# One run of value products per group in a fused attention block, with a fifth slot for the far tile

## The edit

Both parts of the value products of a group now stand behind the turning of the far unit of the same step; before, the first part stood ahead of the fourth fill. The far unit of that step would then overwrite the slot that the group's first head still holds, so the far side gets a fifth slot in `probsT`. The orders of ScalarE and VectorE are as they were.

```diff
-            TSLOTS = {FAR: HG, NEAR: HG + 2}
-            TBASE = {FAR: 0, NEAR: HG}
+            TSLOTS = {FAR: HG + 1, NEAR: HG + 2}
+            TBASE = {FAR: 0, NEAR: HG + 1}
...
                         fill(s, 2)
                         if job_after(s, EARLY_JOBS):
                             head_job(*job_after(s, EARLY_JOBS))
-                        if group_after(s):
-                            values(*group_after(s), 0)
                         fill(s, 3)
                         if job_after(s, HEAD_JOBS):
                             head_job(*job_after(s, HEAD_JOBS))
                         turn(FAR, s)
                         if group_after(s):
-                            values(*group_after(s), 1)
+                            for part in range(2):
+                                values(*group_after(s), part)
                         if job_after(s, TAIL_JOBS):
                             tail_job(*job_after(s, TAIL_JOBS))
                         if not far_tail_late(s):
                             turn_tail(FAR, s)
                         fill(s, 4)
```

## The computation

```python
att = jnp.einsum('bhqd,bhkd->bhqk', q, k) * (1.0 / math.sqrt(hd))
att = jnp.where(causal, att, -jnp.inf)
att = jax.nn.softmax(att, axis=-1)
att = att * decay_weight_matrix(T)      # zero from a distance of 512 keys on
y = jnp.einsum('bhqk,bhkd->bhqd', att, v)
```

## Baseline

| | before |
|---|---|
| time, median of 3 | 1412.49 us |
| profiled execution: its own time, span | 1414.48 us, 1412.4 us |
| ScalarE busy | 1273.7 us (90%) |
| TensorE busy | 1260.0 us (89%) |
| VectorE busy | 956.6 us (68%) |
| exponentials that keep nothing but the sum (L1071) | 768, 1162 ns each |
| exponentials into `fast_probs` (L1071) | 512, 980 ns each |
| value products (L934) | 4800, 180.3 us busy |
| clock granted to TensorE, mean of the span | 0.971 |

### Its profile

The page is one execution under the profiler, slowest core; times in us unless marked ns, Lnnn a source line. Parts: engine busy times, 40 slices in busy tenths (PEclk is TensorE's granted clock), DMA queues, the critical chain, the costliest instruction groups (busy, mean ns, idle before and its releaser), DMA issues.

```text
span 1412.4 us, 28807 instructions
## 1 busy us (share of the span) xinstructions
PE 1260.0 (89%) x11067; PEld 746.0 (53%) x11067; DVE 956.6 (68%) x2082; ACT 1273.7 (90%) x2628; POOL 194.8 (14%) x405
## 2 busy tenths in 40 slices
PE   7995489999999999999999999999999998888784
PEld 5553244555555555555555555555555554444442
DVE  3853267777777777777777777777777776655454
ACT  2544399999999999999999999999999999999991
POOL 0323000030303030111102030303020111103030
PEclk9997599999999999999999999999999999999996
DMA  4698510000010101010000001010101010000000
GB/s 149 237 296 282 150 31 11 7 18 26 20 27 20 27 20 27 20 28 20 20 19 15 26 16 27 20 27 20 28 16 28 16 28 16 17 18 12 24 4 13
DMA packets 94448, 64.62 MB, mean 46 GB/s; under 512 B 59596, under 2 KB 89571, under 8 KB 94307
## 3 DMA queue, kind: packets, MB, share of 16 engines
q1 hardware_dynamic: 94306, 62.75, 15.0%
HBM read 41.74 MB, written 20.97 MB: 44 GB/s over the span
## 4 chain that ended last, share of the span: by engine, by line
PE 35%; ACT 34%; DVE 7%; issue 6%; ACTq 0%; DVEq 0%
ACT fast_s_ps L1071 21%; PE fast_s_ps L877 16%; ACT fast_probs L1071 13%; PE fast_t_ps L934 6%; PE fast_t_ps L903 5%; PE fast_t_ps L919 4%; DVE fast_negmax L1130 3%; PE fast_t_ps L963 2%; DVE fast_probsT L1149 2%; PE fast_s_ps L886 1%; PE fast_t_ps L945 1%; DVE fast_y_sb L1168 1%; DVE fast_probsT L1139 0%; PE fast_t_ps L976 0%; DVE fast_root_t L1231 0%
## 5 line engine op out<-in xcount | busy, mean ns | idle before, releaser
L1071 ACT ACTIVATE fast_s_ps<-fast_s_ps,fast_negmax 128x1024 f32<-128x1024 f32 (+4 forms) x768 | 859.3, 1162 | 3.7 <-PE fast_s_ps L877 3.2
L877 PE MATMUL fast_s_ps<-k_stack,fast_q_stack 96*128 96x512 bf16 (+3 forms) x2448 | 666.3, 355 | 82.0 <-ACT fast_probs L1071 40.6
L1071 ACT ACTIVATE fast_probs<-fast_s_ps,fast_negmax 128x640 f32<-128x640 f32 (+7 forms) x512 | 501.7, 980 | 0.3 <-DVE fast_negmax L1130 0.3
L1130 DVE TENSOR_REDUCE fast_negmax<-fast_s_ps 128x1 f32<-128x512 f32 (+3 forms) x512 | 339.8, 664 | 127.3 <-PE fast_s_ps L886 114.8
L1139 DVE TENSOR_TENSOR fast_probsT<-fast_t_ps,fast_dec_c 128x384 f32<-128x384 f32 (+2 forms) x512 | 276.5, 540 | 182.8 <-PE fast_t_ps L903 181.8
L877 PEld LDWEIGHTS fast_s_ps<-k_stack,fast_q_stack 96*128 96x128 bf16 x2448 | 202.1, 98 | 346.9 <-ACT fast_probs L1071 110.2
L1071 ACT ACTIVATION_READ_ACCUMULATOR fast_s_ps<-fast_s_ps,fast_negmax 128x1 f32 x768 | 267.8, 349 | 0.0
L903 PE MATMUL fast_t_ps<-ident,fast_probs 128*128 128x128 f32 x1488 | 249.9, 275 | 16.4 <-DVE fast_y_sb L1168 15.5
L903 PEld LDWEIGHTS fast_t_ps<-ident,fast_probs 128*128 128x128 f32 x1488 | 182.8, 141 | 63.9 <-DVE fast_y_sb L1168 22.6
L1149 DVE TENSOR_TENSOR fast_probsT<-fast_t_ps,fast_dec_c 128x256 f32<-128x256 f32 x464 | 191.9, 413 | 11.1 <-PE fast_t_ps L919 0.5
L919 PE MATMUL fast_t_ps<-ident,fast_probs 128*128 128x128 f32 x912 | 187.0, 285 | 5.6
(11 more groups left out here) (117 smaller groups left out, 723.5 us busy)
## 6 DMA issues: line engine op xcount, KB each, us to landing
parts_d<-part SPq DMA_DIRECT2D x24, 512.0 KB, 4.3
k_stack<-parts_d SPq DMA_DIRECT2D x96, 128.0 KB, 3.0
fast_q_stack<-parts_d SPq DMA_DIRECT2D x384, 32.0 KB, 2.1
fast_vals<-v_d SPq DMA_DIRECT2D x36, 128.0 KB, 2.5
xs<-x_dram SPq DMA_DIRECT2D x8, 512.0 KB, 6.6
v_d<-w SPq DMA_DIRECT2D x8, 512.0 KB, 5.7
fast_xb<-x_dram SPq DMA_DIRECT2D x32, 128.0 KB, 2.2
out_dram<-fast_xb SPq DMA_DIRECT2D x32, 128.0 KB, 2.0
```

What stands on the lines that cost most here:

```text
L877: return nc.tensor.matmul(s_ps[:, n % SLOTS, at:at + w], q, k_stack[:, h, k0:k0 + w], start=True, stop=stop)
L1071: nc.scalar.activation(dst, src, ACT.Exp, bias=negmax[:, p % 2, side, h:h + 1], scale=-1.0, accum_out=sums[:, p % 2, side, h, c:c + 1]).th ...
L1130: nc.vector.tensor_reduce(out=negmax[:, p % 2, side, h:h + 1], in_=s_ps[:, n % SLOTS, CW - P * min(MAXW, b1 - b0):CW], axis=AX_X, op=ALU.m ...
```

## Timing with the edit

Run time went up by 0.57%.

The changed kernel took 1419.84 us, the median of eight runs (1416.60 to 1423.31), against 1412.38 us for the kernel before, also eight runs (1411.23 to 1413.18). The ratio is 1.0057, with a 95% interval of 1.0042 to 1.0071: slower, by 7.5 us, and outside the range that was given.

The account below looks back on a forecast made before the run. ScalarE was taken to bound the attention; added fourth-fill waits in pairs 5 to 7 summed to 1.8 to 3.5 us, about 2 us if part is absorbed, giving 1414.3 us, range 1410.5 to 1418.

Parts of the forecast that it names:

- ScalarE sets the pace, so little can be won.: Attention: ScalarE busy 200.00 of 200 us, TensorE 192.08; only ScalarE's losses in steps carrying a group can be won.
- The fourth fill must wait for a first exponential of 1024 columns, 1.26 us.: Pairs 5 to 7: fill starts 1.26 us after that exponential; pair 7 loses 1.8 us, pairs 5 and 6 at most half each.
- The price of one group: Pair 7, four groups of each side: TensorE would lose 0.15 us per far group and 0.31 us per near group.
- Pairs 13 to 15 have few near blocks and room to absorb it.: Groups of pairs 13 to 15: the fourth fill's added wait is absorbed, so no loss was counted.
- At 640 columns the exponential is done in time: The ten other pairs: the first exponential ends before the fourth fill needs it, so no loss was counted.
- only the order differs: TensorE between third and fifth fill: same fills, turns and 40 value products, so in most pairs nothing moves.
- The other side, a gain to 1408 us: Some 80 group steps at 640 columns: fill uses products' 0.18 us wait, 0.06 us each; over 0.2% faster, chance 0.14.

Follow-up runs that it names:

- The second profiled execution of the changed kernel: The changed kernel unaltered, run again on the same chip as the run with both put back: 1423.07 us, ratio 1.0060 to the kernel before.
- the first four experiments: Fifth slot alone, 1411.73 us; first part back at head 14, 1416.33 us, or in wide pairs, 1415.38 us; first part between fourth fill and far turn, 1435.97 us.

## Review

### Why the prediction was wrong

The forecast was 1414.3 us, most likely within 0.2%, with a range up to 1418 us; measured were 1419.84 us. The direction of the central value was right, the size was a quarter of the real one (1.9 us against 7.5 us). Two steps failed: the far groups of the pairs 13 to 15 were set at no loss and lost 4.1 us, and head 14 had no term and lost 3.6 us. Below, a wide pair is one of the pairs 5 to 7 and 13 to 15, whose far tile has a newest part of more than 640 columns, and excess is the time by which ScalarE's exponentials started later than their own rhythm.

**The main cause.** The first part of the value products, 24 of a group's 40, was what TensorE did while two other things finished. Moving it behind the fourth fill left TensorE waiting for them, and that is the 7.5 us. The larger one is the step's first exponential, which the fourth fill needs: in the group steps of the wide pairs TensorE waited up to 0.81 us for it. The other is VectorE's copy of the normed tile at head 14, which the far unit's turn needs. With the first part put back in the wide pairs alone the ratio to before fell from 1.0057 to 1.0010; with it put back at head 14 alone, to 1.0019; with both, to 0.9992 (0.9981 to 1.0004). The fifth slot alone, with the order of before, gave 0.9989 (0.9976 to 1.0002). The two gains, 6.6 and 5.4 us by these ratios, add up to more than 7.5 us: 1.3 us of head 14 lie in wide pairs and are in both, and the ratios come from different chips with intervals of 1.6 to 2.0 us either way. In the traces, falls of the clock left out, they are 5.1 and 3.8 us, and 8.2 us with both.

**"ScalarE sets the pace, so little can be won."** This held. ScalarE is busy 199.78 of 200 us after, and what it loses in a step with a late fifth fill is not won back.

**"The fourth fill must wait for a first exponential of 1024 columns, 1.26 us."** This held: 1.28 us was measured in pair 7. The loss in the groups of pairs 5 to 7, head 14 apart, was 2.4 us where 1.8 to 3.5 us were forecast for all groups of these pairs; with their head 14 it was 3.7 us. The price of one group was a little too high: a near group of pair 7 was to lose 0.31 us and lost 0.20 us (head 10), as the single run of 40 products gave 0.12 us back. The Trainium skill says on the page "TensorE: Matmul & The Clock Gate", section "Step-by-step: what each phase is for", that only weight loads are pulled ahead and the matrix products stay in program order. The trace agrees: in a far group of pair 15, 24 products that ran 0.47 us after the first exponential in the kernel before stood, in the kernel after, behind a fill that waited until 1.35 us.

**"Pairs 13 to 15 have few near blocks and room to absorb it."** This step failed, and it is one of the two large misses: their twelve far groups lost 4.1 us more than with the fifth slot alone, up to 0.48 us each. (Against the profiled execution of before it is 3.0 us, as a fall of the clock cost that one 1.1 us in such a group.) The near groups of these pairs, which have fewer products, did lose nothing; but a far group has its 40 products there all the same. The few near blocks make TensorE ready sooner, so it waits longer (0.81 us against 0.52 us in pair 7), while the fifth exponential is due at the same 3.61 us. For the far groups the fewer near blocks were counted as slack behind the products, where they are idle time ahead of the fill.

**Head 14 was not looked at.** The sum had no term for it; the measured one is 3.6 us of excess, the other large miss: 0.2 to 0.55 us in each of the pairs 1 to 12 and nothing in the other four. The diff shows the turn of the normed tile just above the line that was taken out, and the timeline of a single head 14 in the kernel before shows VectorE's copy running while the 24 products do. With the first part between fill and turn, the fill just as early, head 14 had 2.6 us of excess instead of 5.5 us, and in pair 3 no more than the other groups: its own term is the copy and not the fill.

**"At 640 columns the exponential is done in time", and "only the order differs".** Both were wrong in themselves and cancelled: in pair 4 the fill waited 0.27 us for an exponential of 640 columns, and the single run of 40 products made up 0.13 us. The fifth fill came 0.09 us later, and ScalarE noticed nothing. The total over the 77 group steps that are neither at head 14 nor a far group of pairs 13 to 15 nor in pairs 5 to 7 was 1.3 us before and 1.4 us after.

**The other side, a gain to 1408 us** from the products no longer waiting for VectorE's tail, did not come: the fourth fill, which took their place, has a later wait. A gain of 0.1 us did show in single steps (pair 8, head 8: 4.80 us before, 4.70 us after), and the steps of heads 1 and 3 lost 3.6 us less. Of that, 1.1 us are the fall of the clock in the profiled execution of before, 0.4 us a step of pair 0 that varies from run to run, and 1.2 us lie in head 1 of the wide pairs, behind the far group of head 0: in pairs 5 to 7, 13 and 14 it was 2.1 us before, 1.1 us after, and 1.9 us with the first part put back in the wide pairs. The loss had only moved a step forward there. The remaining 0.9 us were not tried by themselves.

### What to carry to other kernels

Before a piece of work is moved on an in-order engine, ask of each instruction that moves up what it waits for, and whether the piece was what covered that wait; the longest form of each producer and the rare steps of a schedule decide, so go through the pairs and heads that differ and not one typical step. Less work ahead of such a place is no slack: the engine arrives sooner and waits longer. If one run is wanted for its shorter handovers, keep it to the steps where what the run saves and the slack behind it make up for the new wait (0.13 and 0.09 us in pair 4): in the 69 steps where it stayed, the order cost nothing, and the kernel took 1412.07 us against 1413.35 us of before, no difference that can be told.

### What the runs showed of the hardware

The order of the same matrix instructions changed how long they took. From the fourth fill on, the sequence fill, three transposes, 40 products took 2.03 us to the next fill; fill, 24 products, transposes, 16 products took 2.30 us; and 24 products, fill, transposes, 16 products took 2.16 us. That is pair 4. The other pairs have fills of other widths and the same differences: 2.08, 2.35 and 2.21 us at head 10 of pair 3, and 1.87, 2.14 and 1.99 us at head 10 of pair 7. Inside none of these stretches does the profile show TensorE idle; why one order hands over faster than another is open. From start to start, transposes followed the fill of pair 4 after 0.39 us, and products followed the same fill after 0.48 us.

TensorE's granted clock fell to half speed for 3 to 7 us in six of the eight profiled executions, in pair 14 or 15. TensorE idles most there: in the changed kernel it is busy 49.83 us of the 65 us from 1320 us on, against 189.39 of 200 us in the stretch from 800 us. The second profiled execution of the changed kernel had two falls in pair 15, and the second hit a group. In every step of this pair up to there TensorE had been idle for 0.81 to 0.83 us ahead of the fourth fill, and never longer:

```profile
1373.49 0.60 PE L877 MATMUL fast_s_ps<-k_stack,fast_q_stack 96*128 96x512 bf16 x2 [0.81 <-ACT fast_probs L1070]
...
1374.36 2.33 PE L934 MATMUL fast_t_ps<-fast_probsT,fast_vals 128*16 128x128 f32 x40
...
1377.70 1.09 ACT L1070 ACTIVATE fast_s_ps<-fast_s_ps,fast_negmax 128x1024 f32<-128x1024 f32 x1 [1.72 <-PE fast_s_ps L877]
```

The 40 products took 2.33 us instead of 1.29 us, and the fifth exponential waited 1.72 us. In the stretches around them the granted clock was this:

```profile
1372.00:1374.00 2.00, 0.79 (x5) 0.43 (x6) 0.29 (x1) 2.00 (x5) 1.78 (x3) 1.00 0.00 0
1374.00:1376.00 2.00, 2.00 (x36) 1.52 (x38) 0.56 (x1) 1.98 (x6) 0.88 (x2) 0.60 0.00 0
1376.00:1378.00 2.00, 2.00 (x21) 0.76 (x10) 0.29 (x1) 0.30 (x1) 0.00 (x0) 0.55 0.00 0
```

TensorE was busy 0.79 of 2 us at full clock, and then the clock stood at its lower level, 1.2 GHz, for most of 4 us. This step alone lost 1.5 us more than in the first execution.

Such falls go with the spread of the runs, in both kernels: the runs that took longer had the lower granted clock over their span. The changed kernel's first eight runs go from 1416.60 us at 0.978 to 1423.31 us at 0.971, and the 25 runs of before beside the first four experiments from 1410.85 us at 0.977 to 1417.69 us at 0.968. So the 6.7 us over which the changed kernel's runs spread are not its own, though before's first eight runs spread over 2.0 us only; and the clocks do not show that the change makes the falls more frequent: over 12 runs the changed kernel has 0.970 to 0.978, before has 0.968 to 0.977.
